# Cross-attention plus FFN block: setup products packed over 128 partitions, weight scaling moved to ScalarE, last pair's FFN in three rounds

**Profiler page.** The page is one execution under the profiler, slowest core; times in us unless marked ns, Lnnn a source line. Parts: engine busy times, 40 slices in busy tenths (PEclk is TensorE's granted clock), DMA queues, the critical chain, the costliest instruction groups (busy, mean ns, idle before and its releaser), DMA issues.

```text
span 875.7 us, 32548 instructions
## 1 busy us (share of the span) xinstructions
PE 831.5 (95%) x12490; PEld 651.6 (74%) x12490; DVE 756.1 (86%) x1271; ACT 759.5 (87%) x1036; POOL 773.5 (88%) x594
## 2 busy tenths in 40 slices
...
DMA packets 68142, 83.62 MB, mean 95 GB/s; under 512 B 13104, under 2 KB 39088, under 8 KB 68080
## 3 DMA queue, kind: packets, MB, share of 16 engines
...
## 4 chain that ended last, share of the span: by engine, by line
PE 56%; DVE 22%; issue 8%; ACT 7%; DMA 3%; SPq 3%; POOL 1%; DVEq 0%; ACTq 0%; POOLq 0%
PE duo L703 11%; PE duo L704 10%; DVE nmax L1031 6%; PE duo L837 6%; PE duo L715 5%; PE duo L784 4%; PE duo L826 4%; PE duo L738 3%; PE duo L740 3%; PE duo L739 3%; ACT p_f L905 3%; PE duo L778 2%; DVE late L1112 2%; DVE heads L1048 2%; PE duo L761 2%
## 5 line engine op out<-in xcount | busy, mean ns | idle before, releaser
L1223 POOL TENSOR_TENSOR p_lo<-p_f,p_hi 128x1024 f16<-128x1024 f32 x250 | 532.6, 2146 | 22.0 <-ACT p_hi L857 21.3
L1031 DVE TENSOR_REDUCE nmax<-duo 128x4 f16<-128x1024 f32 x256 | 308.2, 1220 | 57.6 <-PE duo L715 56.8
L905 ACT ACTIVATE p_f<-duo 128x1024 f32<-128x1024 f32 x256 | 252.5, 1029 | 28.7 <-PE duo L704 17.6
L857 ACT ACTIVATE p_hi<-p_f 128x1024 f16<-128x1024 f32 x256 | 265.0, 1059 | 0.3
L703 PE MATMUL duo<-xc,km 128*128 128x256 f16 x1024 | 240.0, 275 | 7.5 <-DMA km<-kk_lo 3.1
L704 PE MATMUL duo<-xc,km 72*128 72x256 f16 x1024 | 239.6, 275 | 0.0
L738 PE MATMUL duo<-g_hi,p_hi 128*128 128x65 f16 x2048 | 197.9, 194 | 1.5 <-DVE gu_lo L1022 0.6
L739 PE MATMUL duo<-g_lo,p_hi 128*128 128x64 f16 x2048 | 197.9, 192 | 0.0
L740 PE MATMUL duo<-g_hi,p_lo 128*128 128x65 f16 x2048 | 197.8, 193 | 0.0
L738 PEld LDWEIGHTS duo<-g_hi,p_hi 128*128 128x128 f16 x2048 | 186.7, 97 | 3.6 <-DVE gu_lo L1022 0.9
L739 PEld LDWEIGHTS duo<-g_lo,p_hi 128*128 128x128 f16 x2048 | 186.1, 98 | 0.9
...
## 6 DMA issues: line engine op xcount, KB each, us to landing
km<-kk_hi SPq DMA_DIRECT2D x128, 256.0 KB, 3.9
km<-kk_lo SPq DMA_DIRECT2D x128, 128.0 KB, 2.4
...
```

The lines of the kernel that those rows point to most:

```text
L857: return nc.scalar.activation(o, i, ACT.Copy)
L905: nc.scalar.activation(p_f[:, e.off % 2, u].rearrange("p h n -> p (h n)"), in_bank("s", e, u), ACT.Exp).then_inc(done["exp"], 1)
L1031: V.tensor_reduce(nmax[:, e.off % 2, it, 4 * odd:4 * odd + 4], in_bank("mx", e, it, odd).rearrange("p (h n) -> p h n", n=N), AX_X, ALU.max ...
L1223: G.tensor_tensor(row(p_lo[:, e.off % 2, u]), row(p_f[:, e.off % 2, u]), row(p_hi[:, e.off % 2, u]), ALU.subtract).then_inc(done["p_lo"], 1)
```

**Timings so far.**

| | us |
|---|---|
| median of 3 runs (lowest, highest) | 876.65 (874.23, 877.62) |
| profiled execution, its own time | 877.69 |
| span of its profile | 875.7 |
| PE busy | 831.5 (95%) |
| POOL busy | 773.5 (88%) |
| ACT busy | 759.5 (87%) |
| DVE busy | 756.1 (86%) |

**Task.**

```
x = x + xattn(layernorm(x), ctx)        # x, ctx: 64 batches of 64 x 256, fp32; 8 heads of 64
x = x + ffn(layernorm(x))               # 256 -> 704 -> 256

def xattn(x, context, Wq, Wkv, Wout, bout):
    q = einsum('oc,bcn->bon', Wq, x)
    kv = einsum('oc,bcm->bom', Wkv, context)
    k, v = split(kv, 2, axis=1)         # each split in 8 heads
    sim = einsum('bhdi,bhdj->bhij', q, k)
    out = einsum('bhij,bhdj->bhid', softmax(sim), v)
    return einsum('oc,bcn->bon', Wout, transposed(out)) + bout

def ffn(x, gate_w, up_w, down_w, gate_s, up_s, down_s):   # weights are -1, 0 or 1, with scales
    g = (x @ gate_w.T) * gate_s
    u = (x @ up_w.T) * up_s
    return ((silu(g) * u) @ down_w.T) * down_s
```

**Modification.** The loop in the middle is untouched. The written lists of start and end are rewritten on all five engines (other order of items and other banks). In the setup the head products are laid out in pairs of heads over 128 partitions, and the scaling goes from GpSimd to ScalarE. At the end, pair 31's round 0 becomes rounds 2 and 3 of four tiles each, and its `down` goes in two groups, 12 products that need rounds 2 and 3, and 5 that need round 1.

```diff
-WARM, WARM_N = 32, 32
+WARM, PAD, WARM_N = 14,22, 32
 PE_BEFORE
-    set_t.0/n6 set_a.0/n2 set_b.0/n0 k:b.0/f2 k:a.0/h1 mx:1b.0/w03 mx:0a.0/w21 mx:0b.0/w03 ffn:3.0/n1 g:b.0/f1
-    mt:b.0/n0 mx:1a.0/w32 ffn:0.0/w0 k:b.1/h2 mt:a.0/n7 s:3a.0/w3 s:2a.0/w1 k:a.1/f0 mx:1b.1/w32 s:3b.0/w1
+    set_t.0/n3 set_a.0/w2 set_b.0/w3 k:b.0/f2 k:a.0/f1 mx:1b.0/w30 mx:0b.0/w02 mx:0a.0/w13 mt:b.0/n5 ffn:3.0/n0
+    g:b.0/f1 mx:1a.0/w23 ffn:0.0/w0 k:b.1/h2 mt:a.0/n7 s:3a.0/w3 s:2a.0/w1 k:a.1/f0 mx:1b.1/w32 s:3b.0/w1 g:a.0/h2
...
 ACT_BEFORE
-    load_kvo.0 xn.0 c_hi.0 x_hi.0 xn.1 x_hi.1 wout_t.0 load_gate.0 c_hi.1 ones:1.0 xn.2 k_hi:b.0 k_hi:a.0
-    load_down.0 c_hi.2 ones:0.0 ffn_hi:3.0 x_hi.2 max_row:b.0 g_hi:b.0 ffn_hi:0.0 max_row:a.0 c_hi.3 k_hi:b.1
+    load_kvo.0 ones:0.0 c_hi.0 xn.0 x_hi.0 wout_t.0 load_gate.0 xn.1 load_down.0 k_hi:b.0 c_hi.1 xn.2 x_hi.1
+    k_hi:a.0 scale_gu.0 scale_d.0 max_row:b.0 ffn_hi:3.0 ones:1.0 g_hi:b.0 c_hi.2 ffn_hi:0.0 max_row:a.0 k_hi:b.1
...
 POOL_BEFORE
-    rstd.0 rstd.1 c_lo.0 x_lo.0 rstd.2 x_lo.1 c_lo.1 scale_gu.0 rstd.3 scale_d.0 p_lo:2a.0 p_lo:3a.0 p_lo:0b.0
+    rstd.0 rstd.1 c_lo.0 x_lo.0 rstd.2 c_lo.1 x_lo.1 rstd.3 rstd.4 c_lo.2 p_lo:3a.0 p_lo:2a.0 p_lo:1b.0 x_lo.2
...
 PE_AFTER
-    av:1b.31/w2 xt.30/n3 down.29/n1 yt.31/n7 gu:1.30/n5 gu:0.30/w0 xt.31/n6 gu:0.31/w3 gu:1.31/n4 down.30/n5
-    down.31/n6
+    av:1a.31/w0 av:0b.31/w2 av:1b.31/w1 xt.30/n1 down.29/n6 yt.31/n0 gu:1.30/n4 gu:0.30/w0 xt.31/n7 down.30/n2
+    gu:2.31/n4 gu:3.31/n3 gu:1.31/n0 down.31/n5 down:1.31/c5
 ACT_AFTER
-    tanh:0.29 h_hi:0.29 xn2.30 xt_hi.30 tanh:1.30 xn2.31 h_hi:1.30 xt_hi.31 tanh:0.30 h_hi:0.30 tanh:0.31
-    tanh:1.31 h_hi:1.31 h_hi:0.31
+    h_hi:0.29 xn2.30 xt_hi.30 xn2.31 xt_hi.31 tanh:1.30 tanh:0.30 h_hi:1.30 h_hi:0.30 tanh:2.31 tanh:3.31
+    h_hi:2.31 tanh:1.31 h_hi:3.31 h_hi:1.31
 DVE_AFTER
-    mean2.31 eps2.31 gate:1.30 nmr2.31 up:1.30 xt_lo.31 gate:0.30 h_lo:1.30 up:0.30 h_lo:0.30 gate:0.31 gate:1.31
-    up:1.31 up:0.31 finish.30 h_lo:1.31 h_lo:0.31 finish.31
+    nmr2.31 xt_lo.31 gate:1.30 gate:0.30 up:1.30 up:0.30 h_lo:1.30 h_lo:0.30 finish.30 gate:2.31 up:2.31 gate:3.31
+    up:3.31 h_lo:2.31 gate:1.31 up:1.31 h_lo:3.31 h_lo:1.31 finish.31
...
+    ROUNDS += [["g0", "g1", "u0", "u1"], ["g2", "g3", "u2", "u3"]]
+    WIDE = {0: (0, 4), 2: (0, 2), 3: (2, 4)}
...
+            def weight_products(own, other, where):
+
+                for hp in range(H // 2):
+                    for odd in range(2):
+                        half, dst = slice(odd * D, (odd + 1) * D), tile_at(where)[:, odd * 512 + hp * D:odd * 512 + (hp + 1) * D]
+                        last = mm(dst, own[half, hp].rearrange("p a c -> p (a c)"), other[half, hp, :], start=True, stop=True)
+                return last
+
+            def small_products(count_of, dst):
+                for _ in range(count_of):
+                    mm(dst[:, 0:WARM_N], ident16[:], ident16[:, 0:WARM_N], start=True, stop=True)
...
             def ffn_weights(e, n, where):
                 what, first_k, end_k = FFN_GROUPS[n]
+                if FFN_TURN[n] == 1:
+                    small_products(PAD, tile_at(where))
...
             def down(pr, k, where):
+
                 dst = bank(int(where[1]))[:, 0:N]
-                pe.wait_ge(done["h_lo"], count("h_lo", pr, final("h_lo", pr, range(2))))
+                halved = isinstance(pr.g, int) and ("gu", 2, "", 2 * pr.g + pr.off) in DONE
+                needed = ((2, 3), (1,))[k] if halved else (0, 1)
+                pe.wait_ge(done["h_lo"], count("h_lo", pr, final("h_lo", pr, needed)))
...
+                own = (slice(0, 12), slice(12, None))[k] if halved else slice(None)
...
+            def scaled(own, col):
+                return nc.scalar.activation(own, own, ACT.Copy, scale=col)
+
+            def scale_gu(e, k):
+                act.wait_ge(ld_f, 8 * 16)
+                for col in (gs_col[:, 0:FT], us_col[:, 0:FT], ts_col[:]):
+                    last = scaled(col, SC)
+                last.then_inc(cols_scaled, 1)
+                act.wait_ge(cols_scaled, 1)
+                for k in range(FT):
+                    scaled(gate_raw[:, k, :], gs_col[:, k:k + 1])
+                    scaled(up_raw[:, k, :], us_col[:, k:k + 1])
+                scaled(tail_raw, ts_col[:]).then_inc(set_done["scale_gu"], 1)
```

More of the change, by code:

```diff
@@ L50, in banks_of @@
         return [(int(where[1]),)]
+    if where[0] == "c":
+        return []
     return [(2 * int(d), 2 * int(d) + 1) for d in where[1:]]
@@ L93 @@
[L93 to L97, removed]
@@ new lines @@
+    s:1a.0/w1 s:1b.0/w3 s:0b.0/w0 mx:0a.1/w12 s:0a.0/w3 mx:0b.1/w20 g:b.1/h3 s:2b.0/w1 ffn:4.0/n0 mt:b.1/n1
+    mx:1a.1/w12 av:1a.0/w3 ffn:1.0/w1 av:0b.0/w2 mt:a.1/n6 k:b.2/h0 s:3a.1/w3 s:2a.1/w1 mx:1b.2/w23 k:a.2/h0
+    av:0a.0/w1 g:a.1/f2 s:1a.1/w3 s:3b.1/w1 s:1b.1/w0 mx:0a.2/w32 s:0b.1/w1 av:1b.0/w0 mx:0b.2/w23 g:b.2/h1
+    s:0a.1/w0 s:2b.1/w2 ffn:5.0/n1 mt:b.2/n0 mx:1a.2/w23 ffn:2.0/w1 av:1a.1/w3 yt.0/n0 av:0b.1/w2 mt:a.2/n7
+    k:b.3/f0 s:3a.2/w3 s:2a.2/w1 mx:1b.3/w23 k:a.3/h0 av:0a.1/w1 g:a.2/f2 s:1a.2/w3 s:1b.2/w0 s:3b.2/w1
@@ new lines @@
+    mx:0a.3/w23 av:1b.1/w0 s:0b.2/w1 mx:0b.3/w23 g:b.3/h0 xt.0/n4 s:2b.2/w1 s:0a.2/w3 yt.1/n5 mt:b.3/n1 gu:1.0/n0
+    mx:1a.3/w32 gu:0.0/w1 av:1a.2/w3 av:0b.2/w2 mt:a.3/n6 k:b.4/f0 s:3a.3/w3 s:2a.3/w1 mx:1b.4/w32 k:a.4/h0
+    av:0a.2/w1 g:a.3/f2 s:1a.3/w3 s:3b.3/w1 s:1b.3/w0 mx:0a.4/w23 s:0b.3/w1 av:1b.2/w0 mx:0b.4/w23 g:b.4/h1
+    down.0/n0 xt.1/n1 mt:b.4/n4 s:0a.3/w3 s:2b.3/w1 gu:1.1/n1 mx:1a.4/w32 gu:0.1/w1 yt.2/n7 mt:a.4/n0 av:1a.3/w2
+    av:0b.3/w3 k:b.5/f0 s:3a.4/w2 s:2a.4/w1 mx:1b.5/w23 k:a.5/h0 av:0a.3/w1 g:a.4/f2 s:1a.4/w3 s:3b.4/w1 s:1b.4/w0
@@ new lines @@
+    mx:0a.5/w32 s:0b.4/w1 av:1b.3/w0 g:b.5/h1 mx:0b.5/w32 xt.2/n0 down.1/n1 s:0a.4/w2 s:2b.4/w1 gu:1.2/n1
+    mx:1a.5/w23 gu:0.2/w1 yt.3/n4 mt:a.5/n0 mt:b.5/n5 av:1a.4/w3 av:0b.4/w2 k:b.6/f0 s:3a.5/w3 s:2a.5/w1
+    mx:1b.6/w32 k:a.6/h0 av:0a.4/w1 g:a.5/f2 s:1a.5/w3 s:3b.5/w1 s:1b.5/w0 mx:0a.6/w32 s:0b.5/w1 av:1b.4/w0
+    g:b.6/h1 mx:0b.6/w23 xt.3/n0 down.2/n1 s:0a.5/w2 s:2b.5/w1 gu:1.3/n0 mt:b.6/n1 mx:1a.6/w32 gu:0.3/w1 yt.4/n1
+    av:1a.5/w3 mt:a.6/n1 av:0b.5/w2 k:b.7/f0 s:3a.6/w3 s:2a.6/w1 mx:1b.7/w23 k:a.7/h0 av:0a.5/w1 g:a.6/f2
@@ new lines @@
+    s:1a.6/w3 s:3b.6/w1 s:1b.6/w0 mx:0a.7/w32 s:0b.6/w1 av:1b.5/w0 g:b.7/h1 mx:0b.7/w23 down.3/n1 xt.4/n0
+    s:0a.6/w2 s:2b.6/w1 gu:1.4/n1 mx:1a.7/w23 gu:0.4/w1 av:1a.6/w2 k:b.8/f0 mt:a.7/n7 mt:b.7/n6 av:0b.6/w2 yt.5/n6
+    s:3a.7/w0 s:2a.7/w1 mx:1b.8/w23 k:a.8/h0 av:0a.6/w1 g:a.7/f2 s:1a.7/w3 s:3b.7/w1 s:1b.7/w0 mx:0a.8/w32
+    s:0b.7/w1 av:1b.6/w0 g:b.8/h1 mx:0b.8/w23 xt.5/n0 down.4/n1 s:0a.7/w2 s:2b.7/w1 mt:b.8/n0 mx:1a.8/w32
+    gu:1.5/n1 gu:0.5/w1 yt.6/n5 mt:a.8/n4 av:1a.7/w3 k:b.9/f0 av:0b.7/w2 s:3a.8/w3 s:2a.8/w1 mx:1b.9/w32 k:a.9/h0
@@ new lines @@
+    c_hi.3 exp:3a.0 exp:2a.0 k_hi:a.1 p_hi:3a.0 exp:3b.0 p_hi:2a.0 g_hi:a.0 exp:1a.0 exp:1b.0 xn.3 exp:0b.0
+    exp:0a.0 p_hi:1b.0 x_hi.2 g_hi:b.1 exp:2b.0 p_hi:0b.0 p_hi:1a.0 ffn_hi:4.0 max_row:b.1 p_hi:0a.0 p_hi:3b.0
+    p_hi:2b.0 ffn_hi:1.0 max_row:a.1 x_hi.3 k_hi:b.2 exp:3a.1 exp:2a.1 p_hi:3a.1 p_hi:2a.1 k_hi:a.2 g_hi:a.1
+    exp:1a.1 exp:3b.1 exp:1b.1 xn.4 p_hi:1b.1 exp:0b.1 p_hi:0b.1 c_hi.4 g_hi:b.2 exp:0a.1 exp:2b.1 p_hi:0a.1
+    max_row:b.2 p_hi:3b.1 xn.5 ffn_hi:5.0 p_hi:1a.1 p_hi:2b.1 ffn_hi:2.0 max_row:a.2 c_hi.5 k_hi:b.3 exp:3a.2
@@ new lines @@
+    exp:2a.2 p_hi:2a.2 k_hi:a.3 p_hi:3a.2 g_hi:a.2 x_hi.4 exp:1a.2 exp:1b.2 exp:3b.2 p_hi:1a.2 p_hi:1b.2 exp:0b.2
+    xn2.0 g_hi:b.3 xt_hi.0 x_hi.5 exp:2b.2 exp:0a.2 p_hi:0b.2 tanh:1.0 xn.6 max_row:b.3 p_hi:3b.2 p_hi:2b.2
+    h_hi:1.0 tanh:0.0 x_hi.6 p_hi:0a.2 max_row:a.3 h_hi:0.0 k_hi:b.4 exp:3a.3 exp:2a.3 p_hi:3a.3 k_hi:a.4
+    p_hi:2a.3 g_hi:a.3 exp:1a.3 exp:3b.3 exp:1b.3 p_hi:1b.3 exp:0b.3 p_hi:3b.3 c_hi.6 xn2.1 g_hi:b.4 p_hi:1a.3
+    xt_hi.1 max_row:b.4 exp:0a.3 exp:2b.3 tanh:1.1 p_hi:0b.3 p_hi:2b.3 tanh:0.1 max_row:a.4 h_hi:1.1 xn.7
@@ L127 @@
+    h_hi:1.5 tanh:0.5 p_hi:2b.7 max_row:a.8 k_hi:b.9 h_hi:0.5 exp:3a.8 exp:2a.8 p_hi:2a.8 k_hi:a.9 p_hi:3a.8
 """)
 DVE_BEFORE = script("""
[L129 to L142, removed]
@@ L143 @@
-    norm:1b.3 max:1b.5 g_lo:b.5 xt_lo.2 finish.1 max:0b.5 gate:1.2 max:2a.5 up:1.2 max:3a.5 h_lo:1.2 x2.3 gate:0.2
-    rsum:1a.4 up:0.2 norm:1a.4 stats2.3 rsum:0b.4 h_lo:0.2 norm:0b.4 mean2.3 eps2.3 stats.10 k_lo:b.6 mean.10
-    max:2b.6 max:3b.6 rsum:0a.4 norm:0a.4 k_lo:a.6 g_lo:a.5 nmr2.3 max:1a.6 max:0a.6 eps.10 rsum:1b.4 norm:1b.4
-    max:0b.6 g_lo:b.6 xt_lo.3 finish.2 max:1b.6 max:3a.6 gate:1.3 max:2a.6 up:1.3 nmr.9 x2.4 gate:0.3 h_lo:1.3
-    up:0.3 rsum:1a.5 norm:1a.5 rsum:0b.5 norm:0b.5 h_lo:0.3 stats2.4 k_lo:b.7 mean2.4 max:3b.7 max:2b.7 rsum:0a.5
@@ L148 @@
-    eps2.4 norm:0a.5 k_lo:a.7 g_lo:a.6 stats.11 max:0a.7 nmr2.4 max:1a.7 rsum:1b.5 norm:1b.5 max:0b.7 g_lo:b.7
-    finish.3 xt_lo.4 max:1b.7 gate:1.4 max:3a.7 mean.11 up:1.4 max:2a.7 h_lo:1.4 gate:0.4 rsum:1a.6 norm:1a.6
```

(116 more changed lines are left out.)

194 lines of the change are left out of this document (85 added, 109 removed).

**Estimate beforehand.** The prediction took the unchanged loop to be bound by TensorE, with only start and end able to move the time. It summed 876.65 - 3.0 + 2.9 = 876.5 and forecast 876.0 us, likely between 870.5 and 880.5.

**After the run.** Slower: a run takes 0.62% more time than it did.

The changed kernel takes 881.48 us (median of 5 runs, 881.40 to 881.59), the kernel before 874.45 us (median of 5 runs, 873.67 to 877.62). The ratio is 1.0062, with a 95% interval of 1.0049 to 1.0075: slower by 0.62%, or 5.4 us. These two medians lie 7.0 us apart, but the kernel before scatters by 4 us from run to run, the changed one by 0.2 us; against the median of 25 later runs of the kernel before (876.09 us) it is 5.4 us. The forecast was 876.0 us, and 881.48 lies above its range.

The account below looks back on a forecast made before the run.

Parts of the forecast that it names:

- the order costs: End: pair 30's down products ahead of pair 31's gate and up products make pair 31's start 5.6 us later.
- the gain of the rounds: End: three rounds and 5 products instead of 17 behind the last take 7.9 us instead of 10.65, 2.75 less.
- the gain at the start: First 60 us: scaling on ScalarE removes TensorE's 2.0 us wait, 2 us won, perhaps 1 more from the other order.
- the sum: Whole kernel: 3.0 us won at the start against 2.9 us lost at the end, 876.5 us, no change that counts.

**Why the prediction was wrong.**

**What decided the time.** The main cause of the 5.4 us is an order in TensorE's list. Pair 30's down products stand ahead of pair 31's gate and up products, although these can start at 859.9 us and the down products can't until 863.7. With that one order undone, and the banks and the lists of ScalarE and VectorE fitted to it, the kernel took 874.24 us instead of 881.48. The order costs twice: pair 31's work starts later, and the wait that it makes brings TensorE's clock to half. With the whole end as before and only the new leading part, it took 876.54 us, against 876.09 us of the kernel before on the same chip.

**The end, taken apart.** The changed kernel is set against the one with only the new leading part. From the start of pair 31's low part of the normalised input to the last down product it took 17.0 us (859.47 to 876.45) against 10.4 us (860.56 to 870.94), 6.6 us more:

- Order: +5.66 us. Pair 31's products start 7.26 us behind the low part `xt_lo` (859.89 to 867.15) instead of 0.14 us, 7.12 us more, and 3.49 - 2.03 = 1.46 us of that is the clock.
- Clock: +2.80 us, 1.46 us in pair 30's down products and 3.38 - 2.04 = 1.34 us in pair 31's. With the waits filled by small products that nobody reads, both groups took 2.03 and 2.04 us, and the kernel 877.73 us.
- Rounds: -1.84 us. From pair 31's first products to the last it takes 9.30 us against 9.80 us, with 1.34 us of slow clock in the 9.30.

The sum is 5.66 + 2.80 - 1.84 = 6.6 us. `xt_lo` itself comes 1.1 us earlier (859.47 against 860.56), so 5.5 us are left, the difference of the two spans (879.1 and 873.6). That the new order of the items ahead of `xt_lo` brings these 1.1 us is likely but not shown by itself: it came at 858.61 to 859.65 us in the four traces with that order, and at 860.56 and 861.86 us in the two with the old one.

**Right: the order costs, and how much.** The prediction saw from the lists that pair 30's down products now hold up pair 31's, and put 5.6 us on it: 3.7 us until they can start and 1.87 us for the products. It measured 5.66 us at full clock, with 3.78 us (859.89 to 863.67) until they start.

**Mis-sized: the gain of the rounds.** The prediction gave the three rounds and the split down 2.75 us: 7.9 us instead of 10.65 from pair 31's first gate and up product to its last down product. The 7.9 us was right at full clock (865.78 to 873.65 with the waits filled) and is 9.30 us in the changed kernel. The 10.65 us held a last group of down products at 2.88 us, part of it at half clock; with that group at 2.03 us the same stretch of the old end took 9.80 us. So the rounds bring 1.84 us with the clock taken out, and with pair 31 back in two rounds the kernel took 883.21 us, 1.7 us more. With the order undone, the stretch from the start of `xt_lo` to the last product is only 0.5 us shorter with three rounds than with two (9.89 and 10.38 us). The split hides little of it: pair 31's first 12 down products start at 873.07 us, and the last low parts that the other 5 need end at 873.55 us (873.27 + 0.28), so I estimate 0.6 us from it.

**Missing: the clock.** This is the term of the end that the prediction left out. The sum took the 17 down products at 1.87 us, their time at full clock. It had itself estimated a wait of 3.7 us in front of them, and the old kernel's own last group, behind a wait of 2.1 us, took 2.88 us, which should have raised the question. After the 4.7 us in which TensorE stood still, the granted clock was 0.50 from 864 to 866 us. The Trainium skill, "TensorE: Matmul & The Clock Gate", section "HAM oscillation — how this bites in real kernels", describes waits after which the array comes back at half rate, there waits for DMA. This trace agrees, with a wait for VectorE: 3.49 us for products that take 2.03 us when the wait is filled. Over both groups of down products the clock cost 2.8 us.

**Wrong: the gain at the start.** The prediction counted 3 us won, because the scaling of the FFN weights left GpSimd and one wait of 2.0 us would go. The kernel with only the new leading part is at 1.0007 of the old (0.9992 to 1.0022). The wait of 2.0 us in front of the FFN weights' transposes did go, but they start at 30.59 instead of 28.01 us. The step that failed is the look at one wait alone: the first product on the keys now starts at 20.05 instead of 17.36 us, since its input lands later, and the first low part of the keys 2.7 us later. It was made good before 160 us, in a stretch in which the old kernel's TensorE stood still for 2.1 of 10 us and the new one for 0.6. The input's first transfer is issued at 11.49 instead of 10.29 us, which is 1.2 of the 2.7 us. Two loads stand earlier in the new lists, the residual's ahead of the first `x` and the down weights at 12.4 instead of 20.4 us. That these delayed the transfer further is likely, but no run took them back, so it stays open.

**Why the sum went to the wrong side.** The prediction had +2.9 us at the end and -3.0 us at the start, which cancelled to 876.5 us (its forecast was set 0.5 us lower). The runs have +5.5 at the end (5.66 + 2.80 - 1.84 - 1.1) and about 0 at the start.
